# Gated graph network on one core: the adjacency matrix loaded in two halves of 64 partitions, and turned on TensorE half by half

## The chip, the cores and the metric

One core of a Trainium2 chip runs the whole kernel. The metric is the device time of one execution in microseconds, the median of several runs. Engines are named as in the profile: PE is TensorE (PEld its weight loads), DVE is VectorE, ACT is ScalarE, POOL is GpSimd, SP is SyncE, whose queue (SPq) issues all DMAs here.

## What is computed

```python
# x: (16, 512, 256) f32, adj: (512, 512) f32, weights of width 256
h = jnp.maximum(_layernorm(x, axis=-1), 0.0)
for _ in range(3):
    a_in = jnp.einsum('nm,bmd->bnd', adj, h)
    a_out = jnp.einsum('nm,bmd->bnd', adj, h)
    av = jnp.concatenate([a_in, a_out], axis=-1)
    z = jax.nn.sigmoid(_lin(av, w3_w, w3_b) + _lin(h, u3_w, u3_b))
    r = jax.nn.sigmoid(_lin(av, w4_w, w4_b) + _lin(h, u3_w, u3_b))
    hv = jnp.tanh(_lin(av, w5_w, w5_b) + _lin(r * h, u5_w, u5_b))
    h = (1.0 - z) * h + z * hv
return x + h
```

The two neighbour sums use the same matrix, so the kernel adds the two halves of each of w3, w4 and w5 and multiplies once.

## The kernel before

The sixteen graphs are worked through in pairs, and each graph takes three steps. Every product is made of three passes over operands that are split into a high and a low part (`_hi`, `_lo`). TensorE needs the adjacency matrix and the weights turned (transposed), which it does itself in the opening, before the loop over pairs.

The order on each engine is written out by hand, and the engines are tied together by semaphores. The opening is the part that matters here:

- SP's queue issues the loads one behind the other: the first graph (`x_in`), the adjacency matrix (`adj_rows`, 1 MB, line 298), u3, w4, the second graph, w3, w5, u5, and the biases.
- PE waits for the identity matrix, turns it 23 times into a bank that nobody reads (`WARMING = 23`, line 554), and then waits for `adj_loaded`. The adjacency matrix lies in `adj_rows` as 128 partitions of 4 x 512 numbers. `prepare(m)` for m of 0 to 3 turns four blocks of 128 x 128 into one bank of PSUM (line 427); a block is read with a step of four elements. The order is `prepare(0)`, `prepare(1)`, `turn_first(0)` (four blocks of the normalised first graph, line 383), `prepare(2)`, `turn_first(1)`, `prepare(3)`, `prepare(4)` (u3, line 440).
- ACT copies each turned bank to `adjT_hi` (line 576) and DVE writes the rest to `adjT_lo` (line 711). Then PE makes the first neighbour sum (`aggregate_first`, line 468), turns w4, w3, w5 and u5 (line 440), and goes on with the products of the steps (line 370).
- POOL makes the identity matrix and adds the halves of w4, w3 and w5 (line 347).

Of the kernel before, what the change touches and what calls it, by code (L numbers as in the profile page):

```python
# [11 lines left out]
P = 128  # L12
# [8 lines left out]
def gated_graph_network(nc, x, adj, w3_w, w3_b, u3_w, u3_b, w4_w, w4_b, w5_w, w5_b, u5_w, u5_b, out):  # L21
    B, N, D = x.shape
    M = N // P
# [4 lines left out]
    with ctx:  # L28
        def sb(name, shape, dt=F32):
            return ctx.enter_context(nc.sbuf_tensor(name, shape, dt))  # L30

        def sem(name):
            return ctx.enter_context(nc.semaphore(name))

        ident = sb("ident", [P, P])
        minus_ident = sb("minus_ident", [P, P])
        to_boundary = sb("to_boundary", [P, 224])
        adj_rows = sb("adj_rows", [P, M, N])
# [36 lines left out]
        bank = [ctx.enter_context(nc.psum_tensor(f"bank{i}", [P, NB], F32)) for i in range(8)]  # L76
# [37 lines left out]

        pool_passed, dve_passed, sp_passed = sem("pool_passed"), sem("dve_passed"), sem("sp_passed")

        adj_loaded = sem("adj_loaded")
        w_loaded = {n: sem(f"{n}_loaded") for n in w_rows}
        bias_loaded = sem("bias_loaded")
        x_copied = [sem(f"x_copied{s}") for s in range(SETS)]  # L120
# [8 lines left out]
        PREP_BANK = [4, 5, 6, 7, 4, 6, 7, 0, 1]  # L129
        BANK_FREE = {M: 1, M + 1: 3, M + 2: 4}  # L130
        FIRST_KEPT = {M + 3: 1, M + 4: 2}
        WARMING = 23
        SUMMED = ["w4", "w3", "w5"]
        BIASES = [u3_b, w4_b, w3_b, w5_b, u5_b]

# [79 lines left out]
        def parts_of_bank(t):  # L215

            return slice(2 * t, 2 * t + 2)

        block = ctx.enter_context(nc.Block())

        @block.sync
        def _(sp):
            def load_weight(name, w):
                sp.dma_start(w_rows[name][:, :, :], w.rearrange("(c p) i -> p c i", p=P)).then_inc(w_loaded[name], 16)

            def load_x(p, s):
                sp.dma_start(x_in[s][:, :, :], x_v[p, s]).then_inc(x_loaded[s], 16)
# [66 lines left out]
                    store_and_refill(p, 0)  # L295

            load_x(0, 0)
            sp.dma_start(adj_rows[:, :, :], adj.rearrange("(q k) n -> q k n", k=M)).then_inc(adj_loaded, 16)
            load_weight("u3", u3_w)
            load_weight("w4", w4_w)  # L300
            load_x(0, 1)
# [10 lines left out]
            for t in range(2):  # L312
                sp.wait_ge(out_summed, graph(PAIRS - 1, 0, t))
                b = parts_of_bank(t)
                sp.dma_start(out_v[PAIRS - 1, 0][:, b, :], x_out[0][:, b, :]).then_inc(out_stored[0], 16)
            for i in (0, 1, ON_PE, 2):
                c, m0, m1 = TAIL[i]
                cols = slice(c * P, (c + 1) * P)
# [46 lines left out]
        def _(pe):  # L365
# [43 lines left out]
            def add_taken(i):  # L409
# [5 lines left out]
                                     start=False, stop=m == m1 - 1)  # L415
                last.then_inc(last_turned, 1)

            def prepare(i):
                name, m = PREP[i]
                dst = bank[PREP_BANK[i]]  # L420
                if name == "adj":
                    if m == 0:
                        pe.wait_ge(adj_loaded, 16)

                    cols = adj_rows[:, :, :].rearrange("q k (p m) -> q k m p", m=M)
                    for k in range(M):
                        last = pe.transpose(dst[:, k * P:(k + 1) * P], cols[:, k, m, :], ident[:, :])  # L427
                else:
                    if name in SUMMED:
                        pe.wait_ge(rows_summed, SUMMED.index(name) + 1)  # L430
                    else:
                        pe.wait_ge(w_loaded[name], 16)
                    if i in FIRST_KEPT:
                        pe.wait_ge(first_kept, FIRST_KEPT[i])
                    else:
                        pe.wait_ge(prep_hi, BANK_FREE[i])
                        pe.wait_ge(prep_lo, BANK_FREE[i])
                    for i_c in range(C):
                        for o_c in range(C):
                            last = pe.transpose(dst[:, i_c * D + o_c * P:i_c * D + (o_c + 1) * P],  # L440
                                                w_rows[name][:, o_c, i_c * P:(i_c + 1) * P], ident[:, :])
                last.then_inc(prep_turned, 1)
# [78 lines left out]
            def slot(p, j, opening, last):  # L521
                first = opening and j == 0
                if not first:
                    candidate_end(*before(p, j))
                aggregate(p, j, first)
                if first:
                    for i in range(M + 1, len(PREP)):
                        prepare(i)
                hidden_part(p, j, first)
                pe.wait_ge(a_hi_ready, unit(p, j))  # L530
                pe.wait_ge(a_lo_ready, unit(p, j))
                if first:
                    weights_split(M + 1)
                for c in range(C):
                    pe.wait_ge(u_copied, unit(p, j, c))
                    linear("w4", u_r[c], c, a_hi, a_lo, start=False, onto=True).then_inc(r_done, 1)
                if first:
                    weights_split(M + 2)
                for c in range(C):
                    linear("w3", agg_z[c], c, a_hi, a_lo).then_inc(z_done, 1)  # L540
                if first:
                    weights_split(M + 4)
                else:
                    pe.wait_ge(cand_ready, unit(*before(p, j)))
                if last and j == UNITS - 1:
                    for i in range(len(TAIL)):
                        last_candidate("w5", a_hi, a_lo, i, stop=False)
                else:
                    for c in range(C):
                        linear("w5", cand_ps[c], c, a_hi, a_lo, stop=False)  # L550

            pe.wait_ge(ident_ready, 1)
            for _ in range(WARMING):
                pe.transpose(turned[0][:, 0:P], ident[:, :], ident[:, :])  # L554
            prepare(0)
            prepare(1)
            turn_first(0)
            prepare(2)
# [406 lines left out]
```

## Time and profile before

| | |
|---|---|
| Median of 3 runs | 933.35 us (933.3 to 933.58) |
| Profiled execution, its own time | 933.35 us |
| Its span (first to last instruction) | 931.6 us |
| PE busy | 926.9 us |
| PEld busy | 769.9 us |
| DVE, ACT, POOL busy | 704.4, 493.0, 24.2 us |

The times are of one core. The 1.75 us between the span and the execution's own time lie ahead of the first and behind the last instruction. Weight loads run beside matmuls, so PEld's time isn't added to PE's. The durations of matmuls include the time in which they are in the pipeline beside their neighbours; how far apart they start is read from the stretches.

### The profile page before, as it was taken

The page shows a single profiled execution, that of the slowest core. Times are in us where ns is not written, and L with a number is a line of the kernel's source. Part 1 is how long each engine was busy: PE and PEld are TensorE (multiplying, and loading weights), DVE is VectorE, ACT ScalarE, POOL GpSimd, SP SyncE. Part 2 cuts the span into 40 slices and gives each one's busy share as a digit, 9 for nine tenths or more (in the row PEclk, how much of TensorE's full clock was granted, in tenths as well). Part 3 has the DMA queues.
Part 4 walks back from the last instruction along what each step waited for, and adds up shares of the span by engine and source line. Part 5 has one row for each costly group of instructions (what it writes and reads, how often), then busy time and mean ns, then how long its engine had stood idle before and what let it go on. Part 6 is the DMA issues. An engine that isn't in the chain of part 4 may idle for free.

```text
span 931.6 us, 12030 instructions
## 1 busy us (share of the span) xinstructions
PE 926.9 (100%) x4139; PEld 769.9 (83%) x4139; DVE 704.4 (76%) x1245; ACT 493.0 (53%) x814; POOL 24.2 (3%) x29
## 2 busy tenths in 40 slices
PE   9999999999999999999999999999999999999998
PEld 8888888888888888888888888888888888888887
DVE  7778877678777787778877688766887579875765
ACT  5655455555654455555554455555554555555543
POOL 3000000000000000000000000000000000000000
PEclk9999999999999999999999999999999999999999
DMA  6221332213322233232232313323233222332112
GB/s 233 84 91 52 124 142 91 90 68 133 115 90 100 78 115 113 90 113 89 91 135 80 122 72 105 130 76 112 90 113 128 75 90 90 125 123 67 46 46 91
DMA packets 55519, 93.55 MB, mean 100 GB/s; under 512 B 7248, under 2 KB 40528, under 8 KB 55376
## 3 DMA queue, kind: packets, MB, share of 16 engines
q1 hardware_dynamic: 55504, 93.35, 28.0%
q8 instruction: 9, 0.15, 0.1%
q14 instruction: 6, 0.05, 0.0%
HBM read 44.05 MB, written 40.89 MB: 91 GB/s over the span
## 4 chain that ended last, share of the span: by engine, by line
PE 100%; POOL 0%; DVE 0%; issue 0%; POOLq 0%
PE bank L370 98%; PE bank L468 1%; PE bank L554 1%; PE bank L427 0%; PE bank L440 0%; PE bank L383 0%; PE bank L392 0%; PE bank L414 0%; PE bank L406 0%; PE bank L401 0%; DVE x_out L832 0%; POOL ident L333 0%; POOL ident L330 0%; POOLq L333 0%; POOL minus_half L331 0%
## 5 line engine op out<-in xcount | busy, mean ns | idle before, releaser
L896 DVE TENSOR_TENSOR rh<-r_buf,hf 128x512 f32<-128x512 f32 x96 | 65.6, 691 | 131.7 <-ACT r_buf L652 131.7
L370 PE MATMUL bank<-adjT_hi,hn_hi 128*128 128x512 f32 x376 | 146.3, 389 | 0.0
L370 PE MATMUL bank<-adjT_lo,hn_hi 128*128 128x512 f32 x376 | 146.3, 389 | 0.0
L370 PE MATMUL bank<-adjT_hi,hn_lo 128*128 128x512 f32 x376 | 146.3, 389 | 0.0
L676 ACT ACTIVATE cand<-bank,gate_bias 128x512 f32<-128x512 f32 x94 | 64.9, 690 | 97.8 <-PE bank L370 97.8
L576 ACT ACTIVATE a_hi<-bank 128x512 fp32r<-128x512 f32 x96 | 56.7, 592 | 110.9 <-PE bank L370 108.7
L652 ACT ACTIVATE r_buf<-bank,gate_bias 128x512 f32<-128x512 f32 x96 | 66.2, 690 | 68.7 <-PE bank L370 68.7
L711 DVE TENSOR_TENSOR a_lo<-bank,a_hi 128x512 fp32r<-128x512 f32 x96 | 65.5, 683 | 43.9 <-ACT a_hi L576 43.9
L576 ACT ACTIVATE u_kept<-bank 128x512 f32<-128x512 f32 x96 | 57.4, 598 | 73.2 <-PE bank L370 73.2
L839 DVE TENSOR_TENSOR cand<-z_buf,cand 128x512 f32<-128x512 f32 x94 | 62.9, 670 | 26.8 <-ACT cand L676 26.7
L370 PEld LDWEIGHTS bank<-adjT_lo,hn_hi 128*128 128x128 f32 x376 | 70.6, 188 | 14.7
L370 PEld LDWEIGHTS bank<-adjT_hi,hn_lo 128*128 128x128 f32 x376 | 70.6, 188 | 14.7
L370 PEld LDWEIGHTS bank<-adjT_hi,hn_hi 128*128 128x128 f32 x376 | 70.6, 188 | 14.6
L370 PE MATMUL bank<-a_hi,w5T_lo 128*128 128x512 f32 (+1 forms) x196 | 75.4, 385 | 0.0
L370 PE MATMUL bank<-rh_hi,u5T_hi 128*128 128x512 f32 (+1 forms) x196 | 75.4, 385 | 0.0
L370 PE MATMUL bank<-rh_lo,u5T_hi 128*128 128x512 f32 (+1 forms) x196 | 75.4, 385 | 0.0
L370 PE MATMUL bank<-a_lo,w5T_hi 128*128 128x512 f32 (+1 forms) x196 | 75.4, 385 | 0.0
L370 PE MATMUL bank<-rh_hi,u5T_lo 128*128 128x512 f32 (+1 forms) x196 | 75.4, 385 | 0.0
L370 PE MATMUL bank<-a_hi,w5T_hi 128*128 128x512 f32 (+1 forms) x196 | 75.4, 385 | 0.0
L370 PE MATMUL bank<-hf_hi,u3T_hi 128*128 128x512 f32 x192 | 74.8, 389 | 0.0
L370 PE MATMUL bank<-hf_lo,u3T_hi 128*128 128x512 f32 x192 | 74.7, 389 | 0.0
L370 PE MATMUL bank<-hf_hi,u3T_lo 128*128 128x512 f32 x192 | 74.7, 389 | 0.0
(115 smaller groups left out, 1869.9 us busy)
## 6 DMA issues: line engine op xcount, KB each, us to landing
h_bounce<-h_blocks SPq DMA_DIRECT2D x47, 512.0 KB, 2.6
h_nodes<-h_bounce SPq DMA_DIRECT2D x188, 128.0 KB, 2.8
x_in<-in_x SPq DMA_DIRECT2D x16, 512.0 KB, 4.4
x_out<-x_in SPq DMA_DIRECT2D x16, 512.0 KB, 2.8
f_bounce<-f_blocks SPq DMA_DIRECT2D x15, 512.0 KB, 2.6
f_feats<-f_bounce SPq DMA_DIRECT2D x60, 128.0 KB, 2.8
out<-x_out SPq DMA_DIRECT2D x14, 512.0 KB, 2.7
w_rows<-in_L_gnn_w_w SPq DMA_DIRECT2D x3, 512.0 KB, 8.1
```

The lines of the kernel that those rows point to most:

```text
L370: last = pe.matmul(dst[:, :], w, m, start=start and i == 0, stop=stop and i == len(passes) - 1, skip_group_check=onto)
L468: done = pe.matmul(agg_z[c][:, :], hn[0][:, m, c * P:(c + 1) * P], adjT[:, m, :], start=m == 0 and hn is hn_hi and adjT is adjT_hi, stop=last)
L554: pe.transpose(turned[0][:, 0:P], ident[:, :], ident[:, :])
L576: return act.activation(dst, src, ACT.Copy)
L652: act.activation(r_buf[:, c, :], u_r[c][:, :], ACT.Sigmoid, bias=gate_bias[:, 0, c:c + 1]).then_inc(r_ready, 1)
L676: act.activation(cand[:, c, :], cand_ps[c][:, :], ACT.Tanh, bias=gate_bias[:, 2, c:c + 1]).then_inc(cand_ready, 1)
L711: return dve.tensor_tensor(dst, src, f32(hi), ALU.subtract)
L839: dve.tensor_tensor(cand[:, c, :], z_buf[:, c, :], cand[:, c, :], ALU.mult).then_inc(zc_ready, 1)
L896: dve.tensor_tensor(rh[:, c, :], r_buf[:, c, :], hf[s][:, c, :], ALU.mult).then_inc(rh_ready, 1)
```

## The change

The load of the adjacency matrix becomes two loads, of partitions 0 to 63 and of 64 to 127, each with a semaphore of its own. PE turns 18 identity blocks instead of 23, waits for the upper half, and turns all its 16 blocks (64 partitions, 64 columns of the turned block) into the four banks. Each `prepare(m)` then turns the four half blocks of the lower half into the other 64 columns. Ahead of the first of them PE waits for the lower half and for its own last upper block (`upper_turned`).

```diff
-        adj_loaded = sem("adj_loaded")
+        upper_turned = sem("upper_turned")
+        adj_loaded = [sem("adj_upper_loaded"), sem("adj_lower_loaded")]
...
-        WARMING = 23
+        WARMING = 18
...
+        def half_rows(b):
+            return slice(b * (P // 2), (b + 1) * (P // 2))
...
-            sp.dma_start(adj_rows[:, :, :], adj.rearrange("(q k) n -> q k n", k=M)).then_inc(adj_loaded, 16)
+            adj_by_rows = adj.rearrange("(q k) n -> q k n", k=M)
+            for b in range(2):
+                part = half_rows(b)
+                sp.dma_start(adj_rows[part, :, :], adj_by_rows[part]).then_inc(adj_loaded[b], 16)
...
+            def turn_rows(m, b):
+                part = half_rows(b)
+                dst = bank[PREP_BANK[m]]
+                if m == 0:
+                    pe.wait_ge(adj_loaded[b], 16)
+                    if b:
+                        pe.wait_ge(upper_turned, 1)
+                cols = adj_rows[:, :, :].rearrange("q k (p m) -> q k m p", m=M)
+                for k in range(M):
+                    at = k * P + b * (P // 2)
+                    last = pe.transpose(dst[:, at:at + P // 2], cols[part, k, m, :], ident[part, part])
+                return last
...
                 if name == "adj":
-                    if m == 0:
-                        pe.wait_ge(adj_loaded, 16)
-
-                    cols = adj_rows[:, :, :].rearrange("q k (p m) -> q k m p", m=M)
-                    for k in range(M):
-                        last = pe.transpose(dst[:, k * P:(k + 1) * P], cols[:, k, m, :], ident[:, :])
+                    last = turn_rows(m, 1)
...
             for _ in range(WARMING):
                 pe.transpose(turned[0][:, 0:P], ident[:, :], ident[:, :])
+            for m in range(M):
+                last = turn_rows(m, 0)
+            last.then_inc(upper_turned, 1)
             prepare(0)
```

PE's order of work in the opening, before. A row is a run of instructions of one line, with what they write and read and the shape of the result:

```order
1 L554 MATMUL bank<-ident 128x128 x23
2 L427 MATMUL bank<-ident,adj_rows 128x128 x8
3 L383 MATMUL bank<-ident,h_first 128x128 x4
4 L427 MATMUL bank<-ident,adj_rows 128x128 x4
5 L383 MATMUL bank<-ident,h_first 128x128 x4
6 L427 MATMUL bank<-ident,adj_rows 128x128 x4
7 L440 MATMUL bank<-ident,u_rows 128x128 x4
8 L468 MATMUL bank<-adjT_hi,hn_hi 128x512 x4
```

The same place after the change, with the semaphores waited for (lines 571, 437 and 391 are lines 554, 427 and 383 of before):

```order
1 L571 MATMUL bank<-ident 128x128 [waits ident_ready]
2 L571 MATMUL bank<-ident 128x128 x17
3 L437 MATMUL bank<-ident,adj_rows 128x64 [waits adj_upper_loaded]
4 L437 MATMUL bank<-ident,adj_rows 128x64 x15
5 L437 MATMUL bank<-ident,adj_rows 128x64 [waits upper_turned,adj_lower_loaded]
6 L437 MATMUL bank<-ident,adj_rows 128x64 x7
7 L391 MATMUL bank<-ident,h_first 128x128 [waits normed]
8 L391 MATMUL bank<-ident,h_first 128x128 x3
9 L437 MATMUL bank<-ident,adj_rows 128x64 x4
```

Five identity blocks are gone, 16 half blocks stand ahead of the first block of before, and the 16 blocks of before are half blocks now; the rest of PE's order is as it was. SP's queue holds one load more:

```order
1 L233 DMA x_in<-in_x 128x1024
2 L306 DMA adj_rows<-in_adj 64x2048 x2
3 L230 DMA u_rows<-in_L_gnn_u_w 128x2x256
4 L230 DMA w_rows<-in_L_gnn_w_w 128x2x512
5 L233 DMA x_in<-in_x 128x1024
```

Everything from u3's load on is one issue later than before.

## Rows read from the trace of the kernel before

**Rows 1.** The page: busy time of each engine.

```profile
PE 926.9 (100%) x4139; PEld 769.9 (83%) x4139; DVE 704.4 (76%) x1245; ACT 493.0 (53%) x814; POOL 24.2 (3%) x29
```

**Rows 2.** The chain that ended last, opening: start us, us, what.

```profile
1.53 5.17 PE bank L554 x23
6.70 1.31 PE bank L427 x8
8.01 0.44 PE bank L383 x4
8.45 0.48 PE bank L427 x4
8.93 0.44 PE bank L383 x4
```

**Rows 3.** Waits of PEld, whole span: waiter, awaited, us, times, longest.

```profile
PEld bank L427 <- DMA adj_rows<-in_adj: 0.3, 1, 0.3
```

**Rows 4.** Timeline of PE around the first adjacency blocks: start us, us, instructions.

```profile
6.56 0.86 PE L427 MATMUL bank<-ident,adj_rows 128*128 128x128 f32 x3
...
7.25 0.76 PE L427 MATMUL bank<-ident,adj_rows 128*128 128x128 f32 x5
7.85 0.27 PE L383 MATMUL bank<-ident,h_first 128*128 128x128 f32 x1
```

**Rows 5.** Durations of the identity and adjacency turns: ns min/median/max.

```profile
L554 PE MATMUL bank<-ident x23: 421/421/477, 1.5 to 6.3; 128*128 128x128 f32 x23
L427 PE MATMUL bank<-ident,adj_rows x13: 273/285/286, 7.3 to 9.6; 128*128 128x128 f32 x13
```

**Rows 6.** Weight loads by group, 5 to 7.24 us, then 7.3 to 10 us.

```profile
L554 PEld LDWEIGHTS bank<-ident 128*128 128x128 f32 x7 | 1.5, 230 | 0.0
L427 PEld LDWEIGHTS bank<-ident,adj_rows 128*128 128x128 f32 x4 | 0.7, 218 | 0.3 <-DMA adj_rows<-in_adj 0.3
...
L427 PEld LDWEIGHTS bank<-ident,adj_rows 128*128 128x128 f32 x12 | 1.7, 208 | 0.0
L383 PEld LDWEIGHTS bank<-ident,h_first 128*128 128x128 f32 x8 | 1.0, 144 | 0.0
```

**Rows 7.** Hand-over from PE to ACT, timeline at 15 us.

```profile
14.71 1.07 PE L468 MATMUL bank<-adjT_lo,hn_hi 128*128 128x512 f32 x4
15.59 0.60 ACT L576 ACTIVATE a_hi<-bank 128x512 fp32r<-128x512 f32 x1 [2.25 <-PE bank L468]
```

**Rows 8.** Stretches, busy time by engine, then PEclk, DMA share, GB/s.

```profile
1.53:3.00 1.47, 1.47 (x7) 1.47 (x8) 0.00 (x0) 0.70 (x2) 0.39 (x2) 1.00 0.80 265
3.00:4.00 1.00, 1.00 (x7) 1.00 (x6) 0.00 (x0) 0.00 (x0) 0.00 (x0) 1.00 1.09 438
4.00:5.00 1.00, 1.00 (x6) 1.00 (x5) 0.91 (x4) 0.00 (x0) 0.00 (x0) 1.00 1.07 434
5.00:6.00 1.00, 1.00 (x6) 1.00 (x6) 0.97 (x7) 0.00 (x0) 0.37 (x1) 1.00 0.87 335
```

**Rows 9.** SP's queue in the opening: start us, us of issue.

```profile
1.21 0.42 SPq L298 DMA_DIRECT2D adj_rows<-in_adj  x1
```

**Rows 10.** Loads into 32 partitions each: the issues, and the stretches they move in.

```profile
24.88 1.76 SPq L277 DMA_DIRECT2D f_feats<-f_bounce  x4
...
26.25:27.00 0.75, 0.75 (x5) 0.63 (x4) 0.75 (x2) 0.75 (x2) 0.00 (x0) 1.00 0.86 266
...
743.40:744.40 1.00, 1.00 (x6) 0.84 (x5) 0.00 (x0) 0.57 (x1) 0.00 (x0) 1.00 0.91 286
```

**Rows 11.** Timeline of DVE and ACT behind the first turned banks.

```profile
8.44 1.28 DVE L711 TENSOR_TENSOR adjT_lo<-bank,adjT_hi 128x512 fp32r<-128x512 f32 x2
...
7.15 0.63 ACT L579 ACTIVATE hn_hi<-h_first 128x512 fp32r<-128x512 f32 x1 [4.91 <-DVE h_first L753]
7.68 1.07 ACT L576 ACTIVATE adjT_hi<-bank 128x512 fp32r<-128x512 f32 x2
```

## The prediction

> **What bounds the kernel now.** I read the page's busy times first. PE is busy for 926.9 of 931.6 us [rows 1], so nothing but PE's own work and its few idle moments can move the end. The chain that ended last says where PE begins to matter: it runs from the first identity turn at 1.53 us to the end on PE alone, and its pieces follow one another without a hole [rows 2]. The list of waits gives one more thing: behind the identity matrix, the only wait of PE's weight loads in the whole span is 0.3 us for the adjacency matrix [rows 3]. So a change in the opening is worth exactly what it shifts the moment at which PE gets through its fixed list. I take as the mark the start of the first block of `h_first`, 7.85 us [rows 4], behind the first eight adjacency blocks; from there the list is the same before and after but for eight blocks.
>
> Two facts of PE are needed. The 23 identity turns start one every 0.216 us ((5.17 - 0.42) / 22, with 421 ns for the last one's own duration) [rows 2, 5]. From 7.25 us on, five adjacency blocks start within 0.60 us, 0.12 us each [rows 4], and four of `h_first` take 0.44 us, 0.11 us each [rows 2]. The column of the granted clock stands at 1.00 throughout, but the spacing halves: before 7.25 us PE is at the lower level (1.2 GHz), after it at the upper (2.4 GHz). And at the upper level an adjacency block takes 0.12 us where a contiguous one takes 0.11, with the same identity on the other side. Its weight load takes 208 ns against 144 [rows 6]. So the block of `adj_rows`, read with a step of four, is the weight operand, and its load, not the streaming of the identity, sets the 0.12 us.
>
> **The change part by part.**
>
> *The warming.* 18 turns at 0.216 us end at 1.53 + 3.88 = 5.42 us. Before, 23 of them ended at 6.50, and the first adjacency block started at 6.56 [rows 4]. So 1.14 us of room is made for the 16 upper half blocks.
>
> *When the halves land.* The queue moved 0.39 MB up to 3.00 us, then 0.44, 0.43 and 0.34 MB in the three microseconds after it [rows 8]. The first graph (0.52 MB) is through at 3.31; graph and adjacency matrix together (1.57 MB) were through at 5.93, and PE was released 0.6 us later. At the same rates the upper half (to 1.05 MB) is through at 4.51 and lands at about 5.1, ahead of 5.42. The lower lands at 6.5 as the whole did, since the second issue (0.42 us [rows 9]) is made long before its bytes are due. Loads into 64 partitions don't stand in the trace. The nearest are loads into 32: four of 128 KB, issued in 1.76 us, moved 266 GB/s in a stretch that lies within the first two of them (partitions 0 to 63), and 286 GB/s over a whole microsecond elsewhere [rows 10]. They were issued at 0.44 us each, which allows 298, so 286 is a lower bound. At 286 the upper half is through at 5.14 and lands at 5.72, which costs 0.3 us more; at 434 it costs nothing. I take nothing, as the four loads were held by their issue.
>
> *The loads behind.* Each is issued 0.42 us later. The queue is never empty up to there [rows 8], so their bytes move when they did. Nothing is charged. Cover gone, it would be at most those 0.42 us.
>
> *The 16 upper half blocks.* A half block has 64 rows of weights and 64 columns to stream, but still 128 columns of weights. The trace holds none. From below: if streaming sets the pace, 0.107 us at the lower level and 0.06 at the upper. From above: load and streaming one after the other, 0.237 and 0.174 (0.13 + 0.107, 0.12 + 0.053). I take the weight load, since it sets the pace of the full blocks already: 0.12 us at the upper level. At the lower level the adjacency loads take 218 ns against 208, so they hardly depend on the level, while contiguous ones go from 144 to 230 [rows 6]; I take 0.13. From 5.42 to 7.24 that makes 14 blocks (1.82 us), and the last two take 0.24: PE is through with the issue of the upper half at 7.48. This is 0.92 us behind the 6.56 of before. 16 half blocks cost more than the five warming turns that they replace.
>
> *The wait on its own last block.* The last upper block starts at 7.36, lasts 0.285 us as the full ones do [rows 5], and its semaphore reaches PE perhaps 0.03 us later (ACT starts at 15.59, the matmul that it waits for, the last but one of its row, ends at 15.56 [rows 7]). So the first lower block starts at 7.68. Behind such a wait the pipeline fills anew: at 6.56 three blocks took 0.69 us before the fourth started, 0.27 for the first if the others took 0.21 [rows 4]. Queued behind this wait is everything on PE. ACT and DVE are waiting for it too, but not as the last: the copy of the first bank could start at 7.68 (behind the copy of `h_first` from 7.15) and would now start at about 8.5 [rows 11], and the neighbour sum needs it only from 10 us on.
>
> *The lower half blocks.* The first takes 0.28 us, the seven behind it 0.12 each: 7.68 + 0.28 + 0.84 = 8.80. The other eight take 0.12 as before, nothing gained.
>
> **Sum:** 8.80 - 7.85 = 0.95 us later, and from there on PE is as late as at the mark, because all that it waits for later (u3's bank, freed by DVE's second half at about 9.1 before [rows 11], and the copies) shifts less than PE does. 933.35 + 0.95 = **934.3 us**; the profiled execution's own time is equal to the median. With the bounds of 0 to 0.3 for the load and 0.107 to 0.16 us for an upper block, the likeliest case reaches from 933.8 to 934.9.
>
> A rule of the skill on the loads speaks against the change, and is weighed with the rivals.
>
> **The rivals.** A difference of 0.2% (1.87 us, so 935.2) is about what a measurement of this kernel can tell from no change.
>
> *Half the partitions, half the rate (slower, 12%).* If a load into 64 partitions moves at half of 434, 217 GB/s, the upper half is through at 5.73 and lands at 6.31, the lower at 8.15 and 8.73. PE idles 0.9 us from 5.42, turns the upper half until 8.32, waits until 8.77 and is at the mark at 9.89: 2.04 us later, 935.4. It decides from about 225 GB/s down. Against it stand the 266 and 286 GB/s of loads into even fewer partitions [rows 10]. The Trainium skill (SBUF — State Buffer, "Door 1: The DMA port swizzle") says that partitions 0 to 63 reach only half of the ports, so that a load into 64 of them gains nothing over one into 32, and has both near 218 GB/s at best; by it the sum would be the 935.4 of this rival. The trace's 286 into 32 partitions lies above that figure.
>
> *The clock rises later (slower, 13%).* PE came to the upper level 5.7 us after its first turn, with full blocks back to back. Now half blocks stand from 5.42 on. If the rise is put off, the strided half blocks lose little, but each contiguous block costs 0.216 instead of 0.11, and the first neighbour sum too is made at half speed. Eight blocks of `h_first` cost 0.85 us more; so it decides when the rise comes later than about 11.0 us. I put this case at 935.6. For it: something else runs in the stretch before the rise. Against it: PE is hardly idle there.
>
> *Load and streaming don't overlap in half blocks (slower, 9%).* With 0.237 and 0.174 us a block the upper half is through at 8.68, the first lower block starts at 8.82, the mark is at 10.32, and the other eight add 0.42: 2.9 us later, 936.2. The Trainium skill (TensorE: Matmul & The Clock Gate, "Part 3", on what overlaps) says that weight loads overlap with running matmuls only where their row groups differ, and half blocks of one half share theirs. This trace doesn't agree for full blocks: their loads share all rows, and 769.9 us of loads lie beside 926.9 us of matmuls in 931.6 us [rows 1].
>
> *Streaming sets the pace (same, slightly faster, 10%).* With 0.107 us the upper half is through at 7.13, the first lower block starts at 7.36 and the mark is at 8.06, 0.2 later; the eight others give back 0.48. Net 0.3 us gained, 933.1. No more can come: even if turning the lower half were free, the bank of u3 is free only at 9.12 [rows 11], 0.45 us before it was turned.
>
> **How the numbers follow.** The likeliest case has 53%, the four rivals 12, 13, 9 and 10%, and 3% are left for what I haven't thought of. The range goes from the gain of the last rival, 933.1, to just short of the serial one, 936.0; in it are the likeliest, the gain, the slow load and most of the late clock. Slower by over 0.2%: about two thirds of the slow load and of the late clock, nearly all of the serial one, 0.25. Faster by over 0.2% has no mechanism here: 0.02. The rest, 0.73, is no difference that can be told.
>
> **What would show it.** In the profile after: 18 identity turns, the first half block at about 5.4 with no wait for a DMA ahead of it; half blocks 0.12 to 0.14 us apart at both levels; a hole of about 0.2 us ahead of the lower half, released by PE itself and not by a DMA; the first block of `h_first` at 8.8; and the same order and spacing from there. Wrong would be: a wait for a half of the matrix of over 0.3 us, half blocks 0.06 or 0.17 us apart, or contiguous blocks behind them still 0.21 us apart.

## The result and the profile after

| | before | after |
|---|---|---|
| Median | 933.43 us (6 runs) | 940.29 us (939.49 to 941.2, 6 runs) |
| Span of the profiled execution | 931.6 us | 938.0 us |

The ratio is 1.0074, with a 95% interval of 1.0061 to 1.0087. The change made the kernel slower by 6.9 us, where I had forecast 1 us and a range that ended at 936.0. The profiled execution took 939.82 us, 6.47 more than that of before; that is what the rows have to account for. Its mean granted clock was 1.000, as in the execution of 939.49 us. In the other four (940.16 to 941.2 us) it was 0.995, so the granted clock fell for a stretch there, which this profile doesn't show.

The whole loss lies ahead of 24 us. The chain that ended last, opening of the kernel after (start us, us, what), answers to [rows 2]:

```profile
1.83 8.46 DMA adj_rows<-in_adj
10.29 0.10 issue
10.39 1.19 PE bank L437 x8
11.58 1.04 PE bank L391 x4
12.63 0.67 PE bank L437 x4
13.30 1.04 PE bank L391 x4
14.34 0.67 PE bank L437 x4
15.01 1.04 PE bank L457 x4
16.05 6.17 PE bank L485 x24
22.22 1.75 PE bank L457 x16
23.97 36.07 PE bank L378 x159
```

The end of the same list before, from the adjacency blocks on:

```profile
6.70 1.31 PE bank L427 x8
...
9.85 0.44 PE bank L440 x4
10.29 5.50 PE bank L468 x24
15.79 1.75 PE bank L440 x16
17.53 6.59 PE bank L370 x29
```

The chain now runs through the second load of the matrix, and its lower half is turned from 10.39 us on, where the whole was turned from 6.70: 3.69 us. The first eight blocks are 0.12 us shorter. Then come the contiguous blocks of lines 391 and 457: four take 1.04 us where they took 0.44, three times 0.60. The two later groups of half blocks take 0.67 instead of 0.48, twice 0.19. The first neighbour sum takes 6.17 instead of 5.50. Together 3.69 - 0.12 + 1.80 + 0.38 + 0.67 = 6.42 us, and the products of the steps start 6.44 us later (23.97 against 17.53). So 3.6 us are a late landing, and 2.85 us are added behind it.

These 2.85 us are of two kinds. The kernel of "The load alone" below has full blocks only, and turns these at the lower clock level (0.21 us each; the column of the granted clock stands at 1.00 there and here, as it did before ahead of the rise, so the level is read from the spacing):

```profile
12.36 0.85 PE bank L386 x4
13.22 0.85 PE bank L431 x4
```

Four contiguous blocks take 0.85 us there, and 1.04 here. Four half blocks take 0.67 here, although half blocks start 0.12 us apart (0.48 for four). Each of the five changes between full and half blocks thus costs 0.19 us, 0.95 in all. What is left is the lower level: three times 0.41 (0.85 against 0.44) and the 0.67 of the neighbour sum, 1.90 us.

PE's timeline in the same stretch answers to [rows 4]:

```profile
8.06 2.18 PE L437 MATMUL bank<-ident,adj_rows 64*128 64x64 f32 x16 [2.42 <-DMA adj_rows<-in_adj]
10.39 1.19 PE L437 MATMUL bank<-ident,adj_rows 64*128 64x64 f32 x8
11.51 1.11 PE L391 MATMUL bank<-ident,h_first 128*128 128x128 f32 x4
```

The 16 upper half blocks waited for their load until 8.06, 2.42 us behind the end of the last identity turn. They took 2.18 us together. Without the duration of the last one (0.32 us) and the 0.06 us by which the second started later than the rest do, that is (2.18 - 0.32 - 0.06) / 15 = 0.12 us each. The loads, by stretches (busy time by engine, PEclk, DMA share, GB/s), answer to [rows 8]:

```profile
4.00:5.00 1.00, 1.00 (x6) 1.00 (x5) 0.91 (x4) 0.00 (x0) 0.00 (x0) 1.00 0.96 213
5.00:6.00 1.00, 0.64 (x3) 0.24 (x2) 0.97 (x7) 0.00 (x0) 0.38 (x1) 1.00 1.07 254
6.00:7.00 1.00, 0.00 (x0) 0.00 (x0) 0.88 (x5) 0.00 (x0) 0.97 (x2) 1.00 0.90 197
7.00:8.00 1.00, 0.00 (x0) 0.00 (x0) 0.93 (x4) 0.63 (x1) 0.14 (x1) 1.00 0.95 189
```

Before, 434 GB/s moved between 4 and 5 us. Now it is 189 to 254, though the DMA engines are as busy (0.90 to 1.07): a packet takes longer. The packets of the matrix, by run, as the traces have them (mean duration of those that start after 3.6 us; the runs below the first two are the experiments that follow):

```
run                               packet    mean ns   last load landed, us
before, 128 partitions            8 KB      326       6.5
after, two loads of 64            8 KB      561      10.3
every second partition, two of 64 8 KB      450       8.2
quarters of 32                    8 KB      580       9.2
every second 4 KB, two of 128     4 KB      224       8.4
closed halves, two of 128         4 KB      173       7.6
```

### The profile page after: what moved, and what is told of

The parts are those of the page before. It is cut to its first block, busy times and chain, and to the rows that moved or that the text cites. A ratio compares the mean times of both kernels' runs of the same rounds, so it can differ in the third digit from the quotient of the medians.

```text
span 938.0 us, 12054 instructions
## 1 busy us (share of the span) xinstructions
PE 930.8 (99%) x4150; PEld 772.5 (82%) x4150; DVE 704.3 (75%) x1245; ACT 493.1 (53%) x814; POOL 24.1 (3%) x29
## 4 chain that ended last, share of the span: by engine, by line
PE 99%; DMA 1%; SPq 0%; DVE 0%; issue 0%
PE bank L378 97%; DMA adj_rows<-in_adj 1%; PE bank L485 1%; PE bank L457 0%; PE bank L437 0%; PE bank L391 0%; PE bank L400 0%; PE bank L422 0%; SPq L306 0%; PE bank L414 0%; PE bank L409 0%; DVE x_out L852 0%; SPq L233 0%
```

## Experiments

The theory after this reading: (1) a load that stays in one half of the partitions moves at about half the rate, which lands the matrix 3.8 us later; (2) PE comes to the upper level late, or loses it, and that costs most of the rest. For (2) there were two candidates: PE standing idle, and the half blocks.

**The load alone.** The kernel before, with

```diff
-            sp.dma_start(adj_rows[:, :, :], adj.rearrange("(q k) n -> q k n", k=M)).then_inc(adj_loaded, 16)
+            adj_by_rows = adj.rearrange("(q k) n -> q k n", k=M)
+            for b in range(2):
+                part = slice(b * (P // 2), (b + 1) * (P // 2))
+                sp.dma_start(adj_rows[part, :, :], adj_by_rows[part]).then_inc(adj_loaded[b], 16)
...
```

> The kernel before with one edit: the adjacency matrix comes in two loads of 64 partitions. PE keeps 23 identity turns and 16 full blocks, and waits for both halves. Theory A (the loads into 64 partitions move at about half the rate, and the lower half lands at 10.3 us instead of 6.5): PE stands idle for 3.8 us, the time is at least 933.4 + 3.8 = 937.2, and 939 to 941 if PE is then also late to reach the upper clock level. Theory B (the half blocks on PE are what costs, and the load is hidden): 933.4 to 934.

Measured: 938.92 us, ratio 1.006 (1.0044 to 1.0075). The list of waits has one line for it:

```profile
PE bank L431 <- DMA adj_rows<-in_adj: 3.7, 1, 3.7
```

Theory A: most of the loss is in the load, with no half block on PE. The time lies just below the 939 to 941 that I had put for an idle PE that is late to the upper level; the two rows of this kernel shown above are that lower level.

**The half blocks alone.** The changed PE order with one load, and `WARMING = 23`.

> One load of 128 partitions as before, 23 identity turns as before, but PE turns the matrix in 32 half blocks, the upper 16 first, with the wait on its own last block between. PE is never idle here before 6.5 us. Theory A (half blocks cost their 0.12 us each, and PE's idle time, not the half blocks, put off the upper level): 16 blocks more by 0.12, 0.35 for the wait: about 2.2 us, 935.6. Rival (half blocks themselves keep PE at the lower level): contiguous blocks still 0.21 us apart after 8 us, 937 to 939.

Measured: 939.16 us, ratio 1.0061 (1.0046 to 1.0077). The rival holds in the time, but in another way than I had put it. The stretches of this kernel show PE reaching the upper level, turning half blocks in it, and losing it (the third number from the end is the granted clock):

```profile
6.10:9.40 3.30, 2.79 (x22) 2.45 (x21) 2.24 (x7) 0.63 (x1) 1.04 (x2) 1.00 1.04 398
9.50:16.20 6.70, 6.70 (x30) 5.34 (x30) 4.43 (x8) 4.68 (x9) 3.75 (x3) 0.50 0.99 345
```

and its chain that ended last shows what PE did meanwhile:

```profile
6.79 2.15 PE bank L434 x16
8.93 0.14 issue
9.07 1.19 PE bank L434 x8
10.26 1.04 PE bank L388 x4
```

PE issued half blocks 0.12 us apart from 6.79 on. It was at the upper level: the last identity turns had started 0.11 us apart, and a half block lasted 280 ns, where it lasted 321 in the changed kernel. From 9.43 to 16.26 us the granted clock was 0.50 (1.2 GHz), with PE busy all the time. The mean granted clock of the four executions was 0.994 to 0.996, so all of them lost the level.

**As much work in full blocks.** The kernel before with `WARMING = 39`.

> The kernel before with 39 identity turns instead of 23: as much added to PE as the 16 half blocks are, but in full blocks. Theory (half blocks, not added work, take the upper level away): PE stays at the upper level from 7.3 us on, 16 blocks by 0.11 more: 1.7 us, 935.1. Rival (any change here puts the level off): 938 or more, as with the half blocks alone.

Measured: 934.25 us, ratio 1.001 (1.0 to 1.0019). The upper level stays (mean granted clock 1.000 in all ten executions); 16 more full blocks cost 0.8 us, less than I said, since 39 turns took only 5.90 us in its trace (the level came before they were over):

```profile
1.53 5.90 PE bank L554 x39
```

So 16 added blocks are not what loses the level. With the same number of added instructions, half blocks cost 4.9 us more (939.16 against 934.25). By the chains, which are 4.8 us apart where the products of the steps start (22.73 against 17.92), 1.9 of this lie ahead of the first block of `h_first` (10.26 against 8.40): the half blocks have to come behind the load, where the identity turns filled the time ahead of it. Another 0.95 are the five changes between full and half blocks, and 2.0 the lower level.

**The load alone, with PE kept busy.** The kernel with two loads of 64 partitions and full blocks, and `WARMING = 55`.

> Two loads of 64 partitions, full blocks, and 55 identity turns instead of 23, so that PE is busy until the lower half lands at 10.3 us. It leaves of the change the late landing alone. Theory (load and clock add up): PE comes to the upper level at 5.5 to 7.3 us and stays there, the first adjacency block starts at 10.4, the mark is at 11.4, 3.5 us later: 936.9. Rival (the clock is not the rest): 938.9, as with 23 turns.

Measured: 937.6 us (5 runs, 936.5 to 938.29), ratio 1.0042 (1.0028 to 1.0057), 0.7 more than forecast, as the lower half landed at 10.9 in its profile. The level stays, as its chain shows:

```profile
11.06 1.21 PE bank L431 x8
12.26 0.44 PE bank L386 x4
```

This is the price of its landing alone, 4.1 us, with a landing 0.6 us later than in the changed kernel's profile. The kernel with 23 turns pays 1.3 us more, 5.4 in all (the ranges, 938.15 to 940.15 and 936.5 to 938.29, overlap a little). In PE's work the two differ in the idle time: the mean granted clock fell to 0.996 in two of the four executions with 23 turns and stayed at 0.999 or 1.000 in all five with 55.

**More turns in the changed kernel.** `WARMING = 30` instead of 18.

> The changed kernel with 30 identity turns instead of 18, so that PE is busy until about 8.0 us, when the upper half lands. Theory A (the idle time from 5.4 to 8.0 us put off the clock's rise): the rise comes at about 7.2 us as before, contiguous blocks 0.11 us apart, and 2.9 us come back: 937.0 to 937.5. Rival (the half blocks put it off, or the clock isn't the cause): 940, as without the turns. In both the halves land at 8.0 and 10.3 us.

Measured: 939.9 us (938.12 to 940.59), no clear difference to 940.29. Theory A missed. PE reached the upper level at 5.55, and its stretches then read:

```profile
5.60:12.30 6.70, 5.14 (x41) 4.57 (x39) 2.87 (x10) 1.54 (x3) 1.42 (x2) 1.00 0.99 280
12.40:19.10 6.70, 6.70 (x26) 5.35 (x26) 5.73 (x12) 4.33 (x9) 3.75 (x3) 0.50 0.98 338
```

The idle time had been taken away in part only (the turns ran at the upper level, the last one started at 6.69, and the half blocks at 8.22), and the level was lost again behind the half blocks. This run has an idle time and half blocks ahead of the loss, and doesn't tell them apart. It also has the one group of contiguous blocks that follows half blocks at the upper level:

```profile
11.83 0.59 PE bank L391 x4
```

That is 0.59 us where it was 0.44 before, so a change from half to full blocks costs 0.15 us at the upper level as well.

**Where the load's time goes.** Four kernels change the form of the load. First, every second partition instead of a closed half: `part = slice(b, P, 2)`.

> The kernel before with the matrix in two loads of 64 partitions each, but of every second partition: 0, 2, 4 and so on, then 1, 3, 5. 
Measured (one run): packets of 450 ns in the mean and 309 in the median, the last load landed at 8.2, 934.88 us. Closed halves with the same PE code gave 938.92. So it matters which 64 partitions a load takes, as theory D says, but not all comes back. The packets that are slow here are early ones: up to 5.5 us they took 551 ns in the mean, from there on 319, no more than with one load. What slowed the early ones is not known. This edit changes which rows of the matrix are read as well; the last experiment separates the two.

Quarters of 32 partitions:

> The kernel before with the matrix in four loads of 32 partitions each, 8 KB for each partition. It asks why the prediction's row misled: there, loads into 32 partitions moved 266 to 286 GB/s, in pieces of 1 KB. Theory D (any load that stays in one half of the partitions moves at about half the rate once its issue doesn't hold it): packets of 8 KB at 500 to 650 ns, the last load lands at 10 us or later. Rival (32 partitions are free of it): 320 ns, 6.5 to 7.5 us.

Measured (one run): 580 ns, landed at 9.2, 937.46 us. Its stretches:

```profile
4.00:5.00 1.00, 1.00 (x6) 1.00 (x5) 0.63 (x2) 0.00 (x0) 0.00 (x0) 1.00 1.00 188
5.00:6.00 1.00, 1.00 (x6) 1.00 (x6) 0.96 (x6) 0.00 (x0) 0.06 (x1) 1.00 0.96 238
6.00:7.00 1.00, 0.70 (x4) 0.30 (x2) 0.85 (x5) 0.00 (x0) 0.97 (x2) 1.00 1.01 221
```

Theory D in the packets; the landing came 0.8 us sooner than I had put it. Loads into 32 partitions, the very kind on which my prediction rested, are slow here.

This run also shows full blocks losing the upper level. PE stood idle for 2.62 us, turned twelve full blocks at the upper level, and had the lower one from 10.9 to 14.3 us:

```profile
10.53 0.44 PE bank L386 x4
10.96 0.86 PE bank L431 x4
11.83 0.85 PE bank L386 x4
```

So half blocks are not needed for it. In the contiguous halves at the end, two waits of 0.7 us at most with full blocks left the granted clock at 1.00.

Eight loads of 64 partitions and 2 KB each:

> The kernel before with the matrix in eight loads of 64 partitions and 2 KB each, 128 KB a load as the loads of the prediction's row. Theory D with the issue as the limit (0.44 to 0.6 us for a load of 128 KB is 220 to 300 GB/s): packets of 2 KB between 84 ns (the time of a load into 128 partitions) and 120, the last load lands at about 7 us, held by its issues. Rival (half the partitions are slow in any size): packets at 150 ns, the last load lands at 8 us or later.

Measured (one run): 938.43 us, landed at 8.9, 213 to 242 GB/s between 4 and 7 us, packets at 119 ns in the mean and up to 143 in single stretches. It fits neither number well: the issues took 5.04 us for eight, 0.63 from one to the next, which by itself allows only 208 GB/s. Not decisive.

The shape of the prediction's row, 32 partitions and four pieces of 1 KB:

> The kernel before with the matrix in eight loads of the very shape of the prediction's row: 32 partitions, four pieces of 1 KB each, 128 KB a load. Theory P (the pieces of 1 KB or the issue of 0.44 us kept that row from showing the slow rate): 250 to 290 GB/s between 4 and 6 us, pieces at 46 to 60 ns, the last load lands at about 6.5 to 7. Rival (those loads were fast because they came late, when nothing else was in the queue): 190 to 230 GB/s, pieces at 75 ns or more, as the 1 KB pieces of u3 in the other runs, the last load lands at 8 or later.

Measured (one run): 939.15 us, landed at 9.7.

```profile
4.00:5.00 1.00, 1.00 (x6) 1.00 (x5) 0.75 (x2) 0.00 (x0) 0.00 (x0) 1.00 0.80 255
5.00:6.00 1.00, 1.00 (x8) 0.99 (x7) 0.95 (x5) 0.00 (x0) 0.21 (x1) 1.00 0.97 208
6.00:7.00 1.00, 0.23 (x3) 0.00 (x0) 0.88 (x5) 0.00 (x0) 0.97 (x2) 1.00 0.73 220
```

Pieces took 46 ns in the median and 65 in the mean, one in nine 85 or more. Mixed again, and here too the issues (5.21 us for eight) hold the rate to about 200. Theory P's rate and landing missed; why the loads of [rows 10] reached 266 within one half stays open.

**Two loads that both reach all partitions.** Of each partition's four rows of the matrix, the first load brings two, `adj_by_rows[:, 2 * b:2 * b + 2, :]`; PE turns full blocks, eight ahead of the second load.

> Two loads that both reach all 128 partitions: of each partition's four rows of the matrix, the first load brings two, the second the other two. PE turns 18 identity blocks, 8 full blocks of the first load, and then 8 full blocks of the second, 16 in all as before. Theory A (what was slow is a load into 64 partitions, not a second load): the first lands at about 5.1, the second at about 6.5; no wait over 0.3 us; 8 blocks are turned ahead of the mark at the lower level; 0.3 to 0.7 us gained, 932.7 to 933.1. Rival (any split of the load costs): a wait of 1 us or more, 935 or more.

Measured: 934.96 us (11 runs), ratio 1.0014 (1.0005 to 1.0023). Better than the halves by partition, but theory A's landing, wait and time were missed: the first load landed at 7.05, PE waited 1.5 us for it, and the rival's wait of 1 us or more came. The packets of the first load took 277 ns, those of the second 175. Here every partition is written, and what differs from a graph's load is that 4 KB of every 8 KB are read. So I changed that:

```diff
-            adj_by_rows = adj.rearrange("(q k) n -> q k n", k=M)
+            adj_by_rows = adj.rearrange("(h q k) n -> h q k n", h=2, k=2)
...
+                sp.dma_start(adj_rows[:, part, :], adj_by_rows[b]).then_inc(adj_loaded[b], 16)
...
+                by_nodes = dst[:, :].rearrange("x (o k h a) -> x h k a o", o=2, k=2, h=2)
+                for k in range(2):
+                    last = pe.transpose(by_nodes[:, b, k, :, :], cols[:, 2 * b + k, m, :], ident[:, :])
```

> As the version with two loads of 128 partitions, but each load reads one closed half of the matrix (the first 256 rows, 4 KB for each partition, as a graph's load does), where that one read 4 KB of every 8 KB. PE turns 16 full blocks as before and writes them with a step of two banks' quarters. Theory S (there it was the reading of every second 4 KB that halved the rate): packets of 4 KB at 159 ns, the first load lands at 5.1 us and the second at 6.5, no wait over 0.3 us, 932.7 to 933.4. Rival (any second load of the matrix is slow): packets of about 290 ns, the first load at 7 us, 934.5 to 936.

Measured: 933.5 us (933.02 to 935.78, 10 runs), ratio 1.0003 (0.9993 to 1.0012): no difference to before. Packets took 173 ns, the first load landed at 5.6, the second at 7.6. Its loads read the same two closed halves of the matrix as the changed kernel's do and differ in where they are written, 128 partitions of 4 KB instead of 64 of 8 KB: 7.6 against 10.3 us. That is the clearest pair on the destination, though the pieces differ in length. Theory S fits the first load (164 ns against 277), but the second load of the kernel above read every second 4 KB as well and took 175 ns, no more than the 181 here. So the way of reading alone doesn't explain its slow first load, and the cause stays open. The landings are 0.5 and 1.1 us later than I had said. What PE does early it then waits for again:

```profile
PE bank L433 <- DMA adj_rows<-in_adj: 1.3, 2, 0.7
```

No version beats the kernel before by more than can be measured.

## Why the prediction was wrong

- **What bounds the kernel:** right. The time moved by what the opening moved, 6.4 us at 24 us and 6.4 in the span.
- **The warming:** right, the last identity turn starts at 5.22.
- **When the halves land:** this is the step that failed. I took nothing, and 0.3 us as the upper bound, from loads into 32 partitions in other pieces at another place [rows 10]. The upper half came 2.9 us later than forecast (8.0 against 5.1), the lower 3.8 (10.3 against 6.5). The changed kernel moved 189 to 254 GB/s, the quarters 188 to 238. I had put such a rate among the rivals at 12% and outweighed it with a row whose shape was not that of the load. I also read more from that row than it holds: 286 GB/s over a whole microsecond are 0.29 MB, more than two loads of 128 KB, so that stretch took in loads into both halves; only the 266 lie in one. The rival itself had the lower half too early (8.73). From 7.5 us on, pieces of u3 moved beside the last packets of the matrix, at 189 to 241 GB/s together. The Trainium skill (SBUF — State Buffer, "Door 1: The DMA port swizzle") has it that a closed half of the partitions reaches half of the ports and 218 GB/s at best. The mean of the changed kernel between 4 and 8 us, 213 GB/s, agrees; the 254 of a single microsecond and the 266 of [rows 10] lie above it. By the same port map every second partition should reach all ports; its median packet of 309 ns agrees, its mean of 450 only in part. The ports themselves are in no row of these traces.
- **The loads behind:** the matrix itself is the last landing on the path; w4, w3, w5 were not waited for. Right in effect.
- **The upper half blocks:** they start 0.12 us apart at both levels, where I had 0.12 at the upper and 0.13 at the lower, read from the weight load's share in the full blocks. Two rivals (streaming sets the pace; load and streaming in series) fall with it. I had 285 ns for the duration; it is 280 at the upper level and 321 at the lower, at which this profile has them.
- **The wait on its own last block:** in this profile the first lower block starts 0.47 us behind the last upper one, but it waited for the lower half's landing. The kernel with half blocks alone shows the wait by itself: 0.43 us, where I had 0.32. The refill behind it took 0.14 instead of 0.28. The sum of the two, 0.57 against 0.60, is right only because the two errors cancel.
- **The other eight half blocks, and from the mark on PE late by the same amount:** wrong too. 2.85 us were added behind the mark. 0.95 of them are the five changes between full and half blocks, a term that I had put at nothing ("The other eight take 0.12 as before"). The other 1.90 are the lower level. The rival of the late clock had the place (contiguous blocks at 0.21 us), but I gave it 13% as a case by itself, and didn't see that the slow load brings it along: PE was idle from 5.6 to 8.06, and then came half blocks. The rivals of 12 and 13% came together here and add up, and I had priced them only one by one; that also ended the range too low.

By the profiled execution, the loss at 24 us is 3.6 us of late landing, 0.95 of changes between full and half blocks, and 1.9 of the lower level. By the medians, a late landing with the level kept costs 4.1 of the 6.9 us. Not shown is how the cost of the level divides between idle time and half blocks: the half blocks lost it with 0.36 us of idle time ahead of them, and full blocks lost it behind 2.62 us. Nor do the four executions of 0.995 have a profile that would show their sum. Not tried was which property of a half block (64 rows of weights or 64 columns streamed) tells.

## What to carry to other kernels

A load cut by partitions is another load, not half of one. Of the cuts tried here only the one whose parts each write all 128 partitions and read a closed region cost nothing. Read a rate only from a row of the same shape. Where warming turns are replaced, the replacement has to be as good at holding TensorE's clock, and a wait that appears in front of them can cost the clock a second time. Where blocks of two shapes take turns on TensorE, each change has a price. Rivals that can come together should be priced together.

## What the runs showed of the hardware that was not expected

- Half blocks (64 rows, 64 columns), issued 0.12 us apart, with PE idle for no more than 0.36 us ahead of them, took TensorE from 2.4 to 1.2 GHz: granted clock 1.00 until 9.43 us and 0.50 until 16.26. Full blocks at the same pace and with no idle time held it (39 turns). Full blocks behind 2.62 us of idle time lost it (quarters).
- Half blocks start 0.12 us apart at both levels; full blocks of the matrix start 0.12 apart at the upper level and 0.21 at the lower.
- A change between full and half blocks cost 0.19 us at the lower level (0.85 us for four contiguous blocks became 1.04) and 0.15 at the upper (0.44 became 0.59).
- The weight load of a half block took 214 ns (median, half blocks alone) against 211 for a full one (55 turns), mostly at the upper level: halving its rows saved nothing.
- Loads into one half of the partitions moved 189 to 254 GB/s with the DMA engines busy at 0.90 to 1.07; packets of 8 KB took 561 ns in the mean instead of 326.
- Of two loads that each read 4 KB of every 8 KB into all partitions, the first had packets of 277 ns in the mean and the second of 175; with closed halves of the matrix it was 164 and 181.
- The issue of a DMA took 0.58 us for the halves and about 0.60 for the eighths (0.63 to 0.65 from one to the next), instead of 0.42.
